# Four places of a Perceiver layer kernel's order changed: an early load of z, an earlier bias add, two VectorE steps at the end of a stage

## The chip, the cores and the metric

The kernel runs on one core of a Trainium2 chip. The metric is the device time of one execution in microseconds. Over 3 runs it took 1048.39 us in the median (1047.91 to 1049.01). The core has five engines that work side by side and meet only at semaphores: TensorE (PE, matrix products), VectorE (DVE), ScalarE (ACT), GpSimd (POOL) and SyncE (SP, which here only issues DMAs). Each engine takes its own instructions strictly in the order in which they are written: one that waits holds up all behind it on its engine.

## The reference, cut to what matters

2048 tokens (32 sequences of 64) with 512 features go through three residual steps:

```python
x = x + xattn(layernorm(x), ctx, mask)         # stage x: cross attention to 256 context tokens
x = x + attn(layernorm(x), wq_a, ..., wo, wo_b)  # stage m: latent attention, 16 heads, causal
x = x + ffn(layernorm(x), up, down, expert, ...) # stage f: squared relu, experts, layernorm

# attn, the step that the change touches
q  = rmsnorm(x @ wq_a.T + b_a) @ wq_b.T + b_b    # per head 128 plain + 64 rotary columns
kv, k_pe = split(x @ wkv_a.T + b); kv = rmsnorm(kv)
q_pe = q_pe * cos + rotate_half(q_pe) * sin
scores = (q_nope @ wkv_b_k @ kv.T + q_pe @ k_pe.T) / sqrt(192) + causal mask
out = softmax(scores) @ kv @ wkv_b_v ; return out @ wo.T + wo_b
```

All matrix products of stage m keep fp32 accuracy by splitting each operand into a high part (rounded to fp32r) and a low part (the rest), and doing three products for one (`mm3`, L44 to L46).

## The kernel before

Stage x leaves its result x1 and the latent vector z of every token in DRAM. Stage m works in 4 **groups** of 512 tokens (4 tiles of 128), and in each group over 4 **units** of 4 heads; unit u = 4g + n is the n-th of group g, and there are 16 (U = 15 is the last). Every engine has its own written list for a unit, called a slot, and the engines' slots overlap like this:

- **PE**, slot u: `q_unit(u)` (four query products of 9 matmuls into two banks `b_z`; the third head needs the first head's bank drained: `q_done`), then `project(u-2, i)` for the tiles i = 0 to 3 (12 matmuls each into `b_score`, `b_prob`, `b_score`, `b_prob`; tile 2 needs the residual add of tile 0 done, which frees its bank), then `weigh(u-1)` (probabilities times kv, needs `pT_lo`), `scores(u)` (needs the rotary queries `qpe_done`), and `rope_half(u+1)`, the rotary queries of the next unit.
- **ACT**, slot u: `exp(u-1)` (L900), then `q_part` for four heads (L883, this drains the query banks), `probs(u-1)` (L889, the high part of the probabilities), `out(u-1)` (L895).
- **DVE**, slot u: `shift(u-1)` (row maxima and subtraction, L989 to L1001, needs `masked`), `rotate(u, 1)`, `invert(u-1)` (row sums, L989 to L1009), `turn_probs(u-1)` (L985), `probs(u-1)` (the low part, L938), the residual adds of unit u-2 (L1017), `out(u-1, 1)`, `turn_scores(u)` (L978), `out(u-1, 0)`, at n = 0 `values(g)` (kv_lo, L938), and `rotate(u+1, 0)` (L952).
- **POOL**, slot u: `mask(u-1)` (L831, adds the causal mask to the scores), `rope_add(u, 0)` (L820), `norm(u-1)` (L837), `rope_add(u, 1)`. At n = 2 `bias_x1(g)` (L825, four adds of wo_b to x1 of the group) stands between `norm` and `rope_add(u, 1)`; the residual adds of the group need it.
- **SP**, slot u: `swap(u)`, eight DMAs of 64 KB in two halves that exchange 32-row blocks of `m_by_sin` into `m_swapped` (L781), which `rope_add` and the next `rotate` need. Then, at n = 2 (in the last group at n = 0, where it is the next stage's load of x2), `load_z(g+1)`: eight DMAs, four of 288 KB and four of 32 KB (L718, L719). At n = 1 of groups 1 to 3: `store_x2(g-1)` (L772), which waits for the last residual add of the group before, and then `load_x1(g)` (L785) into the same tile, four DMAs of 256 KB.

So the tile `m_x` is shared by successive groups: it is stored and loaded again between the residual adds of two groups. All these DMAs leave from SP, through one hardware queue.

The last units of stage m are written out by hand together with the first steps of stage f (function `program`). There `m["out"](U - 1, ...)`, `m["turn_scores"](U)`, `m["probs"](U)` and f's `square` and `split_weights` are steps of DVE; PE's `project(2, U-1, i)` needs all four `out` splits of unit U-1, and its `weigh(G, U)` needs `pT_lo` of unit U and two `relu` of ACT.

Of the kernel before, what the change touches and what calls it, by code (L numbers as in the profile page):

```python
# [663 lines left out]
def stage_m(nc, ctx, A, scratch, mem, banks, w, x):  # L664
# [92 lines left out]
    def sync(sp):  # L757

        def load_tables():
            sp.dma_start(cos[:], A["rope_cos_turned"]).then_inc(s["tables"], 16)  # L760
            sp.dma_start(sin[:], A["rope_sin_turned"]).then_inc(s["tables"], 16)
            sp.dma_start(wo_b[:], bcast_rows(A["L0_attn_wo_b"])).then_inc(s["tables"], 16)

        def first_z():
            for par in range(2):
                sp.wait_ge(x["s"][f"z_stored{par}"], 32)
            load_z(sp, 0)

        def store_x2(g):
            sp.wait_ge(s["x2_done"], T4 * UNITS * (g + 1))  # L770
            for c in range(PARTS):
                sp.dma_start(x2_t[g, c], x1[part(c)]).then_inc(s["x2_stored"], 16)  # L772

        def swap(u):

            for m in range(HU // 2):
                sp.wait_ge(s["by_sin"], 2 * u + m + 1)
                sp.wait_ge(s["qpe_done"], 2 * u + m)
                for quad in range(4):
                    to, of = slice(32 * quad, 32 * quad + 32), slice(32 * (quad ^ 1), 32 * (quad ^ 1) + 32)  # L780
                    sp.dma_start(swapped[to], by_sin[of]).then_inc(s["swapped"], 16)  # L781

        def load_x1(g):
            for c in range(PARTS):
                sp.dma_start(x1[part(c)], x1_t[g, c]).then_inc(s["x1_loaded"], 16)  # L785

        def slot(g, n, u, z_read):
            swap(u)
            if n == (2 if has_next(g) else 0):
                sp.wait_ge(s["kv_lo"], g + 1)  # L790
                sp.wait_ge(s["k_turned1"], g + 1)
                if has_next(g):
                    load_z(sp, g + 1)
                else:
                    z_read()
            if n == 1 and runs(g, n, UNITS):
                store_x2(g - 1)
                sp.wait_ge(s["x2_stored"], 16 * PARTS * g)
                load_x1(g)

        def groups(z_read):
            load_x1(0)
            slots(sp, lambda g, n, u: slot(g, n, u, z_read))

        return dict(load_tables=load_tables, first_z=first_z, groups=groups, swap=swap, store_x2=store_x2)

    def gpsimd(pool):
        q = nc.gpsimd
        q.memset(causal[:], 0.0).then_inc(s["setup"], 1)
        pool.wait_ge(s["setup"], 1)  # L810
        for c in range(PARTS):
            rows = causal[part(c)].rearrange("p (h k) -> p h k", k=QB)
            q.affine_select(out=rows, in_=rows, compare_op=ALU.is_ge, fill=-BIG, base=0,
                            pattern=[[0, HU], [-1, QB]], channel_multiplier=1).then_inc(s["consts"], 1)
        pool.wait_ge(s["consts"], PARTS)

        def rope_add(u, m):
            pool.wait_ge(s["by_cos"], 2 * u + m + 1)
            pool.wait_ge(s["swapped"], 64 * (2 * u + m + 1))
            q.tensor_tensor(qpe[:, m], qpe[:, m], swapped[:], ALU.add).then_inc(s["qpe_done"], 1)  # L820

        def bias_x1(g):
            pool.wait_ge(s["x1_loaded"], 16 * PARTS * (g + 1))
            for j in range(T4):
                q.tensor_tensor(x1[:, j], x1[:, j], wo_b[:], ALU.add).then_inc(s["x1_biased"], 1)  # L825

        def mask(u):

            pool.wait_ge(s["s_turned"], 2 * (u + 1))
            own = sc[:].rearrange("p (b w n) -> p b w n", b=2, w=3)[:, :, 0::2]  # L830
            q.tensor_tensor(own, own, causal[:].unsqueeze(1).unsqueeze(1).broadcast_to([P, 2, 2, HU * QB]),  # L831
                            ALU.add).then_inc(s["masked"], 1)

        def norm(u):
            pool.wait_ge(s["inverted"], u + 1)
            e = sc[:].rearrange("p (n k) -> p n k", k=QB)
            q.tensor_tensor(e, e, rs[:].rearrange("p b w h -> p (b w h)").unsqueeze(2).broadcast_to([P, BLOCKS, QB]),  # L837
                            ALU.mult).then_inc(s["normed"], 1)

        def slot(g, n, u):  # L840
            if runs(g, n, 1):
                mask(u - 1)
            rope_add(u, 0)
            if runs(g, n, 1):
                norm(u - 1)
            if n == 2:
                bias_x1(g)
            rope_add(u, 1)

        def groups():  # L850
            pool.wait_ge(s["tables"], 48)
            slots(pool, slot)

        return dict(groups=groups, rope_add=rope_add, mask=mask, norm=norm)
# [957 lines left out]
def program(nc, A, scratch, out):  # L1812
# [3 lines left out]
    with ExitStack() as ctx:  # L1816
# [137 lines left out]
        @block.vector  # L1954
        def _(dve):
            x, w, m = X["vector"](dve), weights.vector(dve), M["vector"](dve)
            x["latent_var"](L - 3)
            x["turned1_lo"](L - 1, 1 - L % 2)
            x["latent_kv"](L - 3, 1 - L % 2)
            x["bias"](L - 2, L % 2)  # L1960
            w["bias"]()
            x["residual"](L)
            w["keys_lo"](0)
            w["keys_lo"](1)
            x["bias"](L - 1, 1 - L % 2)
            x["latent_var"](L - 2)
            x["turned1_lo"](L, L % 2)
            x["latent_kv"](L - 2, L % 2)
            w["keys_lo"](2)
            w["keys_lo"](3)  # L1970
            x["latent_var"](L - 1)
            w["keys_lo"](4)
            x["latent_kv"](L - 1, 1 - L % 2)
            x["bias"](L, L % 2)
            for f in range(5, 8):
                w["keys_lo"](f)
            x["latent_var"](L)
            for f in range(8, 10):
                w["keys_lo"](f)
            x["latent_kv"](L, L % 2)  # L1980
            for f in range(10, weights.KEY_FILLS):
                w["keys_lo"](f)
            for j in range(8):
                w["values_lo"](j)
            m["latent"](0, 0)
            m["latent"](0, 1)
            w["values_lo"](8)
            m["latent"](0, 2)
            m["latent"](0, 3)
            for j in range(9, HEADS - weights.LATE):  # L1990
                w["values_lo"](j)
            m["tables"]()
            dve.wait_ge(weights.s["q_bias"], 1)
            f = F["vector"](dve)
            m["groups"](w["values_lo"], lambda j: f["first_var"](0, j))
            m["shift"](U - 1)
            dve.wait_ge(M["s"]["x1_biased"], PAIRS)
            f["norm0"](0, 0)
            m["invert"](U - 1)
            m["rotate"](3, U, 1)  # L2000
            m["turn_probs"](U - 1)
            f["turned"](0, 0)
            f["norm0"](0, 1)
            m["residual"](G, U - 2, 0)
            f["turned"](0, 1)
            f["norm0"](0, 2)
            m["residual"](G, U - 2, 1)
            m["probs"](U - 1)
            f["turned"](0, 2)
            f["norm0"](0, 3)  # L2010
            m["residual"](G, U - 2, 2)
            f["turned"](0, 3)
            m["residual"](G, U - 2, 3)
            f["split_weights"](0)
            m["out"](U - 1, 1)
            m["out"](U - 1, 0)
            m["turn_scores"](U)
            f["split_weights"](1)
            m["residual"](G, U - 1, 0)
            m["shift"](U)  # L2020
            m["residual"](G, U - 1, 1)
            m["invert"](U)
            m["residual"](G, U - 1, 2)
            f["split_weights"](2)
            m["turn_probs"](U)
            f["split_weights"](3)
            m["probs"](U)
            f["square"](0, 0)
            m["residual"](G, U - 1, 3)
            f["square"](0, 1)  # L2030
            m["out"](U, 1)
            m["out"](U, 0)
            f["square"](0, 2)
            m["residual"](G, U, 0)
            f["split_weights"](4)
            for i in range(1, 4):
                m["residual"](G, U, i)
            for c in range(3, 16):
                f["chunk"](0, c)
                if 4 <= c < 12:  # L2040
                    f["split_weights"](c + 1)
            f["tail"](0)
            f["groups"]()
# [141 lines left out]
```

## Time and profile before

| what | value |
|---|---|
| median of 3 runs | 1048.39 us (1047.91 to 1049.01) |
| the profiled execution | 1049.01 us, its span 1047.2 us (1.8 us lie outside it) |
| PE busy | 97% of the span |
| DVE, ACT, POOL busy | 48%, 31%, 29% |
| chain that ended last | PE 86%, DVE 4%, DMA 3%, issue 3%, SP's queue 2% |
| mean granted clock of PE | 0.997 |

The span runs from the first to the last instruction of the profiled execution. The engines' shares show how full each is; the chain follows the end of the program back from releaser to released, and its shares say on whom the time hangs. Times below are in us from the start of the span. Stage m lies at about 177 to 650 us, a unit takes 27.3 us in the middle of it, and the first PE work of units 5 and 6 stands at 302.8 and 330.1 us. PE is pipelined: the duration in a matmul's row (0.39 us) is longer than the distance to the next (0.23 us).

### The profile page before, as it was taken

The numbers are of one execution on the slowest core, as the hardware profiler recorded it, in microseconds if no ns is written. First come the engines' busy times: TensorE is split into PE (matmuls) and PEld (weight loads), VectorE is DVE, ScalarE is ACT, GpSimd is POOL, SyncE is SP. The second block draws the span as 40 slices with busy tenths as digits, with TensorE's granted clock in tenths as the row PEclk, the third lists the DMA queues.
The fourth block names the chain that finished last, engine by engine and source line by source line (L and its number), as shares of the span: only waits on it lengthen the run. The fifth ranks groups of instructions, "written<-read, shape, count | busy, mean of one in ns | idle before, by whom it ended". The sixth has DMA issues, their size and how long they took to land.

```text
span 1047.2 us, 19174 instructions
## 1 busy us (share of the span) xinstructions
PE 1016.7 (97%) x7617; PEld 830.5 (79%) x7617; DVE 502.6 (48%) x946; ACT 327.8 (31%) x598; POOL 299.5 (29%) x347
## 2 busy tenths in 40 slices
PE   5999999999999999999999999999999999999997
PEld 2677786788888788878887887888888888888885
DVE  3666557555554555535555674442512342243114
ACT  3566546322322232222222242442322132213220
POOL 2343363342220412232223311421331134204312
PEclk9999999999999999999999999999999999999999
DMA  9999974130004300250024243500020002000101
GB/s 358 413 419 401 383 298 126 33 71 22 22 21 92 76 15 19 62 106 21 21 62 101 62 161 82 181 1 1 1 81 1 1 1 81 1 1 1 41 1 41
DMA packets 41532, 101.60 MB, mean 97 GB/s; under 512 B 7465, under 2 KB 11844, under 8 KB 36964
## 3 DMA queue, kind: packets, MB, share of 16 engines
q1 hardware_dynamic: 39716, 96.82, 27.8%
q10 hardware_dynamic: 1728, 3.54, 0.9%
q8 instruction: 63, 1.03, 0.4%
q14 instruction: 25, 0.20, 0.1%
HBM read 74.65 MB, written 17.30 MB: 88 GB/s over the span
## 4 chain that ended last, share of the span: by engine, by line
PE 86%; DVE 4%; DMA 3%; issue 3%; SPq 2%; POOL 1%; ACT 1%; DVEq 0%; POOLq 0%; ACTq 0%
PE b_z L44 7%; PE b_z L46 7%; PE b_z L45 7%; PE b_turn L44 4%; PE b_turn L45 4%; PE b_turn L46 4%; PE b_score L44 4%; PE b_score L46 4%; PE b_score L45 4%; PE b_prob L46 4%; PE b_prob L44 4%; PE b_prob L45 4%; PE b_read L45 3%; PE b_read L44 3%; PE b_read L46 3%
## 5 line engine op out<-in xcount | busy, mean ns | idle before, releaser
L1540 POOL TENSOR_TENSOR f_hT_lo<-f_h,f_hT_hi 128x512 fp32r<-128x512 f32 x64 | 82.0, 1281 | 241.5 <-ACT f_hT_hi L1595 233.0
L1656 DVE TENSOR_TENSOR f_h<-f_h 128x512 f32<-128x512 f32 x64 | 45.4, 710 | 152.9 <-ACT f_h L1588 152.9
L831 POOL TENSOR_TENSOR m_sc<-m_sc,m_causal 128x512 f32<-128x512 f32 x16 | 22.0, 1378 | 194.9 <-DVE m_sc L978 194.9
L820 POOL TENSOR_TENSOR m_qpe<-m_qpe,m_swapped 128x512 f32<-128x512 f32 x32 | 41.7, 1303 | 121.9 <-DMA m_swapped<-m_by_sin 121.9
L44 PE MATMUL b_z<-m_zT_lo,m_wq_hi 128*128 128x512 f32 x192 | 74.8, 390 | 0.0
L46 PE MATMUL b_z<-m_zT_hi,m_wq_hi 128*128 128x512 f32 x192 | 74.7, 389 | 0.0
L45 PE MATMUL b_z<-m_zT_hi,m_wq_lo 128*128 128x512 f32 x192 | 74.7, 389 | 0.0
L883 ACT ACTIVATE m_qT<-b_z,m_q_bias 128x512 f32<-128x512 f32 x64 | 43.9, 686 | 64.0 <-PE b_z L46 59.0
L44 PE MATMUL b_score<-m_wvo_lo,m_oT_hi 128*128 128x512 f32 x128 | 51.5, 403 | 5.8 <-DVE m_x L1017 5.5
L1595 ACT CAST f_hT_hi<-f_h 128x512 fp32r<-128x512 f32 x64 | 39.8, 622 | 55.2 <-DVE f_h L1656 55.2
L46 PE MATMUL b_score<-m_wvo_hi,m_oT_hi 128*128 128x512 f32 x128 | 50.6, 395 | 0.0
L44 PE MATMUL b_prob<-m_wvo_lo,m_oT_hi 128*128 128x512 f32 x128 | 50.6, 395 | 0.0
L45 PE MATMUL b_score<-m_wvo_hi,m_oT_lo 128*128 128x512 f32 x128 | 50.5, 395 | 0.0
L44 PE MATMUL b_z<-f_down_lo,f_hT_hi 128*128 128x512 f32 x128 | 50.4, 394 | 0.0
L46 PE MATMUL b_z<-f_down_hi,f_hT_hi 128*128 128x512 f32 x128 | 49.9, 390 | 0.0
L44 PE MATMUL b_turn<-f_xnT_lo,f_up_hi 128*128 128x512 f32 x128 | 49.9, 390 | 0.0
L45 PE MATMUL b_read<-f_xnT_hi,f_up_lo 128*128 128x512 f32 x128 | 49.9, 390 | 0.0
L46 PE MATMUL b_prob<-m_wvo_hi,m_oT_hi 128*128 128x512 f32 x128 | 49.9, 390 | 0.0
L46 PE MATMUL b_read<-f_xnT_hi,f_up_hi 128*128 128x512 f32 x128 | 49.9, 390 | 0.0
L44 PE MATMUL b_read<-f_xnT_lo,f_up_hi 128*128 128x512 f32 x128 | 49.8, 389 | 0.0
L45 PE MATMUL b_prob<-m_wvo_hi,m_oT_lo 128*128 128x512 f32 x128 | 49.8, 389 | 0.0
L45 PE MATMUL b_z<-f_down_hi,f_hT_lo 128*128 128x512 f32 x128 | 49.8, 389 | 0.0
(278 smaller groups left out, 2798.9 us busy)
## 6 DMA issues: line engine op xcount, KB each, us to landing
x_ctx_in<-ctx_rows_dram SPq DMA_DIRECT2D x16, 1024.0 KB, 14.6
x_ctxT<-ctx_turned_dram SPq DMA_DIRECT2D x15, 1024.0 KB, 14.4
m_swapped<-m_by_sin SPq DMA_DIRECT2D x128, 64.0 KB, 2.0
m_raw<-attn_raw_dram SPq DMA_DIRECT2D x6, 768.0 KB, 10.8
m_z_in<-z_scratch SPq DMA_DIRECT2D x16, 288.0 KB, 4.1
x_x_all<-x_dram SPq DMA_DIRECT2D x16, 256.0 KB, 15.0
m_x<-x_scratch SPq DMA_DIRECT2D x16, 256.0 KB, 4.9
x_scratch<-m_x SPq DMA_DIRECT2D x16, 256.0 KB, 4.0
```

Source lines behind the costliest of these rows:

```text
L44: nc.tensor.matmul(out, lh, rl, start=first, stop=False)
L45: nc.tensor.matmul(out, ll, rh, start=False, stop=False)
L46: return nc.tensor.matmul(out, lh, rh, start=False, stop=last)
L820: q.tensor_tensor(qpe[:, m], qpe[:, m], swapped[:], ALU.add).then_inc(s["qpe_done"], 1)
L831: q.tensor_tensor(own, own, causal[:].unsqueeze(1).unsqueeze(1).broadcast_to([P, 2, 2, HU * QB]), ALU.add).then_inc(s["masked"], 1)
L883: a.activation(qT[:, h], b_q[h % 2][:], ACT.Identity, bias=q_bias[:, HU * n + h:HU * n + h + 1]).then_inc(s["q_done"], 1)
L1540: q.tensor_tensor(hT_lo[k % 6][:], h[:, k % 2], hT_hi[k % 6][:].bitcast(F32), ALU.subtract).then_inc(s["h_lo"], 1)
L1595: a.copy(hT_hi[k % 6][:], h[:, k % 2]).then_inc(s["h_hi"], 1)
L1656: v.tensor_tensor(h[:, k % 2], h[:, k % 2], h[:, k % 2], ALU.mult).then_inc(s["squared"], 1)
```

## The change

Three sorts of edits: SP loads the z of the next group at n = 0 of a group instead of n = 2; POOL does `bias_x1(g)` at the end of slot n = 1 instead of inside slot n = 2; and in DVE's list at the end of stage m `turn_scores(U)` goes ahead of `out(U-1, 0)`, and `probs(U)` goes behind `square(0, 0)` and the last residual add of unit U-1. No instruction is added or removed, and the last group's SP order stays as it was.

```diff
--- before.py
+++ after.py
@@ -786,7 +786,7 @@
 
         def slot(g, n, u, z_read):
             swap(u)
-            if n == (2 if has_next(g) else 0):
+            if n == 0:
                 sp.wait_ge(s["kv_lo"], g + 1)
                 sp.wait_ge(s["k_turned1"], g + 1)
                 if has_next(g):
@@ -843,9 +843,9 @@
             rope_add(u, 0)
             if runs(g, n, 1):
                 norm(u - 1)
-            if n == 2:
+            rope_add(u, 1)
+            if n == 1:
                 bias_x1(g)
-            rope_add(u, 1)
 
         def groups():
             pool.wait_ge(s["tables"], 48)
@@ -2013,8 +2013,8 @@
             m["residual"](G, U - 2, 3)
             f["split_weights"](0)
             m["out"](U - 1, 1)
+            m["turn_scores"](U)
             m["out"](U - 1, 0)
-            m["turn_scores"](U)
             f["split_weights"](1)
             m["residual"](G, U - 1, 0)
             m["shift"](U)
@@ -2024,9 +2024,9 @@
             f["split_weights"](2)
             m["turn_probs"](U)
             f["split_weights"](3)
-            m["probs"](U)
             f["square"](0, 0)
             m["residual"](G, U - 1, 3)
+            m["probs"](U)
             f["square"](0, 1)
             m["out"](U, 1)
             m["out"](U, 0)
```

POOL, in the loop over groups 1 and 2; the pieces below begin with the last rope_add of slot n = 1 (L831 the mask, L820 rope_add, L837 norm, L825 the bias on x1, L823 its wait for the load of x1):

```order
 L820 TENSOR_TENSOR m_qpe<-m_qpe,m_swapped 128x512
-L829 ISA
-L831 TENSOR_TENSOR m_sc<-m_sc,m_causal 128x2x2x128
-L818 REGISTER_ALU
-L819 REGISTER_ALU
-L820 TENSOR_TENSOR m_qpe<-m_qpe,m_swapped 128x512
-L837 TENSOR_TENSOR m_sc<-m_sc,m_rs 128x768
 L823 ISA
 L825 TENSOR_TENSOR m_x_160<-m_x_160,m_wo_b 128x512 x4
+L829 ISA
+L831 TENSOR_TENSOR m_sc<-m_sc,m_causal 128x2x2x128
```

The wait for x1 and the four adds now stand ahead of slot n = 2's mask; mask, rope_add and norm follow them.

SP, group 0, before (L785 the load of x1, L781 the swaps, eight per unit, L718 and L719 the loads of z):

```order
L785 DMA m_x_160<-x_scratch 32x4x512 x4
L781 DMA m_swapped<-m_by_sin 32x512 x24
L718 DMA m_z_in<-z_scratch 32x4x576
L719 DMA m_z_in<-z_scratch 32x4x64
L718 DMA m_z_in<-z_scratch 32x4x576
L719 DMA m_z_in<-z_scratch 32x4x64
L718 DMA m_z_in<-z_scratch 32x4x576
L719 DMA m_z_in<-z_scratch 32x4x64
L718 DMA m_z_in<-z_scratch 32x4x576
L719 DMA m_z_in<-z_scratch 32x4x64
L781 DMA m_swapped<-m_by_sin 32x512 x8
```

SP, group 0, now:

```order
L785 DMA m_x_160<-x_scratch 32x4x512 x4
L781 DMA m_swapped<-m_by_sin 32x512 x8
L718 DMA m_z_in<-z_scratch 32x4x576
L719 DMA m_z_in<-z_scratch 32x4x64
L718 DMA m_z_in<-z_scratch 32x4x576
L719 DMA m_z_in<-z_scratch 32x4x64
L718 DMA m_z_in<-z_scratch 32x4x576
L719 DMA m_z_in<-z_scratch 32x4x64
L718 DMA m_z_in<-z_scratch 32x4x576
L719 DMA m_z_in<-z_scratch 32x4x64
L781 DMA m_swapped<-m_by_sin 32x512 x24
```

The eight loads of z moved from behind three units' swaps to behind the first unit's; groups 1 and 2 have the same move.

DVE at the last unit, where its weights are split for stage f (L1645), L938 is a split (`out` or `probs`), L978 turn_scores, L1656 f's square, L1017 a residual add:

```order
 L985 STREAM_TRANSPOSE m_pT<-m_sc 128x768
 L1645 TENSOR_TENSOR f_down_lo<-f_down_raw,f_down_hi 128x2048
-L938 TENSOR_TENSOR m_pT_lo<-m_pT,m_pT_hi 128x768
-L1656 TENSOR_TENSOR f_h<-f_h 128x512
-L1017 TENSOR_TENSOR m_x_160<-b_prob,m_x_160 128x512
+L1656 TENSOR_TENSOR f_h<-f_h 128x512
+L1017 TENSOR_TENSOR m_x_160<-b_prob,m_x_160 128x512
+L938 TENSOR_TENSOR m_pT_lo<-m_pT,m_pT_hi 128x768
 L1656 TENSOR_TENSOR f_h<-f_h 128x512
```

The low part of the last probabilities (`m_pT_lo`) moved behind one square and one residual add. Earlier in the same list:

```order
 L938 TENSOR_TENSOR m_oT_lo<-b_turn,m_oT_hi 128x4x4x32
 L938 TENSOR_TENSOR m_oT_lo<-b_read,m_oT_hi 128x4x4x32
+L978 STREAM_TRANSPOSE m_sc<-b_turn 128x6x64
+L978 STREAM_TRANSPOSE m_sc<-b_free 128x6x64
 L938 TENSOR_TENSOR m_oT_lo<-b_z,m_oT_hi 128x4x4x32 x2
-L978 STREAM_TRANSPOSE m_sc<-b_turn 128x6x64
-L978 STREAM_TRANSPOSE m_sc<-b_free 128x6x64
 L1645 TENSOR_TENSOR f_up_lo<-f_up_raw,f_up_hi 128x4x256
```

The last two of unit U-1's four `out` splits moved behind the two transposes of unit U's scores.

## Rows read from the trace of the kernel before

**Rows 1.** the page, part 1: busy us, share of the span and instructions of each engine.

```profile
PE 1016.7 (97%) x7617; PEld 830.5 (79%) x7617; DVE 502.6 (48%) x946; ACT 327.8 (31%) x598; POOL 299.5 (29%) x347
```

**Rows 2.** the waits of PE: line, what it waited for, us in total, times, longest us.

```profile
PE b_score L44 <- DVE m_x L1017: 5.5, 4, 2.2
...
PE b_score L1343 <- DVE m_wvo_lo L1378: 1.5, 1, 1.5
```

**Rows 3.** timeline, POOL at unit 6: start us, us, line, operation [idle before].

```profile
327.14 1.30 POOL L831 TENSOR_TENSOR m_sc<-m_sc,m_causal 128x512 f32<-128x512 f32 x1 [13.71 <-DVE m_sc L978]
...
342.04 5.72 POOL L825 TENSOR_TENSOR m_x<-m_x,m_wo_b 128x512 f32<-128x512 f32 x4
```

**Rows 4.** timeline, SP around unit 6 (a span of several issues where x4 stands).

```profile
322.89 3.64 SPq L772 DMA_DIRECT2D x_scratch<-m_x  x4
329.68 1.88 SPq L785 DMA_DIRECT2D m_x<-x_scratch  x4
...
342.15 0.33 SPq L718 DMA_DIRECT2D m_z_in<-z_scratch  x1
```

**Rows 5.** issues of 331.2 to 331.6 us: the last DMA of x1; us to landing.

```profile
m_x<-x_scratch SPq DMA_DIRECT2D x1, 256.0 KB, 5.7
```

**Rows 6.** issues of 345.1 to 345.5 us: a late DMA of z; us to landing.

```profile
m_z_in<-z_scratch SPq DMA_DIRECT2D x1, 288.0 KB, 4.7
```

**Rows 7.** timeline, DVE at unit 6.

```profile
322.01 0.69 DVE L1017 TENSOR_TENSOR m_x<-b_prob,m_x 128x512 f32<-128x512 f32 x1 [1.94 <-PE b_prob L46]
...
329.69 0.94 DVE L989 TENSOR_REDUCE m_tops<-m_sc 128x24 f32<-128x768 f32 x1
...
337.63 0.75 DVE L952 SCALAR_TENSOR_TENSOR m_by_sin<-b_read,m_rope_bias,m_sin 128x512 f32<-128x512 f32 x1 [5.72 <-DMA m_swapped<-m_by_sin]
```

**Rows 8.** timeline, ACT at unit 6.

```profile
331.94 0.85 ACT L900 ACTIVATE m_sc<-m_sc 128x768 f32<-128x768 f32 x1 [6.33 <-DVE m_sc L1001]
332.69 0.67 ACT L883 ACTIVATE m_qT<-b_z,m_q_bias 128x512 f32<-128x512 f32 x1
```

**Rows 9.** timeline, PE at unit 6.

```profile
334.20 0.39 PE L44 MATMUL b_z<-m_zT_lo,m_wq_hi 128*128 128x512 f32 x1
...
346.12 0.47 PE L44 MATMUL b_score<-m_wvo_lo,m_oT_hi 128*128 128x512 f32 x1 [2.25 <-DVE m_x L1017]
```

**Rows 10.** timeline, DVE at the first units of groups 0 and 1.

```profile
194.34 0.65 DVE L938 TENSOR_TENSOR m_kv_lo<-m_z_in,m_kv_hi 128x512 fp32r<-128x512 f32 x1
...
200.37 0.75 DVE L952 SCALAR_TENSOR_TENSOR m_by_sin<-b_read,m_rope_bias,m_sin 128x512 f32<-128x512 f32 x1 [1.19 <-DMA m_swapped<-m_by_sin]
...
300.82 0.83 DVE L938 TENSOR_TENSOR m_kv_lo<-m_z_in,m_kv_hi 128x512 fp32r<-128x512 f32 x1
...
306.22 0.75 DVE L952 SCALAR_TENSOR_TENSOR m_by_sin<-b_read,m_rope_bias,m_sin 128x512 f32<-128x512 f32 x1 [1.11 <-DMA m_swapped<-m_by_sin]
```

**Rows 11.** timeline, PE at unit 5.

```profile
316.38 0.39 PE L44 MATMUL b_score<-m_wvo_lo,m_oT_hi 128*128 128x512 f32 x1
```

**Rows 12.** timeline, PE in group 2, at unit 10.

```profile
460.10 0.47 PE L44 MATMUL b_score<-m_wvo_lo,m_oT_hi 128*128 128x512 f32 x1 [2.01 <-DVE m_x L1017]
```

**Rows 13.** the stretch behind that wait: us, busy of each engine, PEclk, DMA share, GB/s.

```profile
460.00:465.00 5.00, 4.90 (x15) 3.89 (x16) 0.66 (x2) 0.00 (x0) 2.95 (x3) 0.66 0.68 132
```

**Rows 14.** timeline, DVE at the last unit.

```profile
613.92 1.28 DVE L938 TENSOR_TENSOR m_oT_lo<-b_z,m_oT_hi 128x512 fp32r<-128x512 f32 x2
615.54 0.58 DVE L978 STREAM_TRANSPOSE m_sc<-b_turn 128x384 f32<-128x384 f32 x1 [0.33 <-PE b_free L1184]
...
629.42 0.94 DVE L938 TENSOR_TENSOR m_pT_lo<-m_pT,m_pT_hi 128x768 fp32r<-128x768 f32 x1
...
632.07 0.69 DVE L1017 TENSOR_TENSOR m_x<-b_prob,m_x 128x512 f32<-128x512 f32 x1 [1.11 <-PE b_prob L46]
```

**Rows 15.** timeline, PE at the last unit.

```profile
615.41 0.50 PE L44 MATMUL b_score<-m_wvo_lo,m_oT_hi 128*128 128x512 f32 x1
...
632.16 0.38 PE L1156 MATMUL b_z<-m_pT_lo,m_kv_hi 32*128 32x256 f32 x2
```

## The prediction

> **What bounds the kernel now.** I read the page first: PE is busy for 1016.7 of 1047.2 us [rows 1], so nearly every microsecond in which PE gets nothing to do is a microsecond of the kernel, and another engine's work costs only where PE ends up waiting for it. The waits of PE come next: in all of stage m they name the residual adds (5.5 us in four waits) and, once, a weight split (1.5 us) [rows 2]. Three of the four waits, of 2.2, 2.0 and 0.8 us, lie at tile 2 of the third unit of groups 1, 2 and 3; the reader is to see the first in [rows 9]: PE could go on only at 346.12. The timelines of the other engines around it say why. The last residual add of group 0 starts at 322.01 [rows 7], SP stores from 322.89 and loads x1 from 329.68 [rows 4], the swaps for the rotary queries queue up behind, and so VectorE's second rotation starts only at 337.63, after 5.72 us of idling [rows 7]. The bias adds of POOL at 342.04 [rows 3] are on the way to the first residual add as well, but only the first of the four.
>
> The questions for each edit are then: which instruction now waits, what stands behind it on its engine, and when PE needs that.
>
> **The bias adds (POOL, groups 1 to 3).** In the slot of unit 5 POOL will sit in its wait for x1 with unit 5's mask behind it. Before, that mask started at 327.14 [rows 3], when x1 had not even been asked for. The last of the four loads is issued at about 331.24 (the span of 1.88 us from 329.68, less the last issue of 0.32) [rows 4] and lands 5.7 us later [rows 5]: 336.9. Four adds follow. In their row they take 5.72 us, beside VectorE's work; at the 1.30 us that POOL's mask, also 128x512, takes [rows 3] they are 5.2, which I take: 342.1. The mask ends at 343.4. The shift takes 2.25 us from its start at 329.69 [rows 7] to the exp at 331.94 [rows 8]: 345.7. On ScalarE the exp stands ahead of the draining of the query banks: 0.75 us, then 0.67 for the first head [rows 8]: 347.1. This head's bank is what PE needs for its third head, whose first matmul started at 334.20 [rows 9]. With 0.1 us for the semaphore PE starts it at 347.2, so it idles for **13.0 us**. It is far outside the cover that unit 6's first two heads give.
>
> The same subtraction in groups 2 and 3, where the load lands 0.4 and 1.6 us earlier against PE's work, gives 12.6 and 11.4: together 37.0. The old waits of 2.2, 2.0 and 0.8 us go: PE resumes at 347.2, reaches tile 2 after 18 + 24 matmuls of 0.227 us (9.5 us), while the first residual add now needs only the q drains, the high and low parts of the probabilities and is due some 9 us after. That is 37.0 − 5.0 = 32.0. Bounds: the adds at 5.72 and a load that is late by 0.5 give +3; a load landing 1 us sooner gives −3.
>
> **The early load of z (SP, groups 0 to 2).** The load waits for kv_lo, which VectorE makes right before the rotation that the next swap needs. In group 1 kv_lo starts at 300.82 and takes 0.83 [rows 10]. Eight issues at 0.5 us (the pitch from 342.15 on [rows 4]) put the last at about 305.3; a late z load lands 4.7 us after its issue [rows 6], at 310.0. The swaps of unit 5 are issued behind it, in the same queue. For the bulk load of x1 the trace shows what follows: the last load landed at 336.9 and the swap's data released VectorE at 337.63 [rows 7], 0.7 later. So the rotation that started at 306.22 [rows 10] starts at about 310.7, 4.4 us late. From such a rotation to PE's tile 2 it took 337.63 to 346.12, 8.5 us [rows 7, 9]: PE resumes at 319.2 instead of 316.38 [rows 11], **2.8 us**; 1.6 us are covered by slack. Group 2 is the same. In group 0 kv_lo starts at 194.34 and the rotation at 200.37 [rows 10]; the same steps delay it by 3.5 us, and PE there already waits for the weight split that VectorE does right behind the low probabilities (1.5 us [rows 2]), so there is no slack: about 3.2. Sum 8.8. If only the issuing delayed the swap (3.4 us, no backlog in the queue) it would be 6; if the swap came as far behind its last bulk issue as with x1 (6.4 us), 11. At the old place nothing is won: the loads at 342.15 stood behind the swaps of their unit and ahead of none that was near.
>
> **The end of the stage (VectorE).** The transposes of the scores start at 615.54 because they wait for PE, and `out(U-1, 0)` was done before in the gap, from 613.92, in 1.28 us [rows 14]. Behind the transposes (1.0 us) it ends at 617.8. PE's next projection needs it and started at 615.41 [rows 15]: 2.4 us. The mask does not come earlier, since the transposes don't. The low part of the last probabilities took 0.94 us from 629.42; it now stands behind the residual add at 632.07, which waits for PE's tile 3 [rows 14]: 632.07 + 0.69 + 0.94 = 633.7 against PE's start of `weigh` at 632.16 [rows 15]: 1.6 us. Together **4.0**, as everything behind each shifts along. Neither can be a gain; each could be at most 0.5 off.
>
> **The clock of TensorE.** After the wait of 2.01 us at unit 10 [rows 12] the granted clock fell to its lower level (1.2 GHz); over the 5 us from 460 the mean is 0.66 of full speed [rows 13], which cost 0.34 × 5 = 1.7 us. After the 2.25 us wait of [rows 9] it did not. I price a stall of 2.8 us and over at one such fall each: six stalls, 10.2 us, less the 1.7 of the fall that goes with its wait: 8.5. The Trainium skill ("TensorE: Matmul & The Clock Gate", section "Part 1: The HAM clock gate") says that the array's clock is halved once the engine has idled and returns only after sustained work. By that rule all six long stalls fall, and the trace's two short waits, one with a fall and one without, leave it open only for the shorter ones.
>
> **Sum.** 32.0 + 8.8 + 4.0 + 8.5 = 53.3 us. Against the profiled execution's own 1049.01 us (span 1047.2 and 1.8 outside) that is 1102.3; this execution stands 0.6 above the median of the runs, so I give **1102**.
>
> **The rivals.**
> - *No fall of the clock at the short stalls.* The wait of 2.25 us without one speaks for it, the one of 2.01 us with one against. The three z stalls then cost 5.1 less: 1097. The range holds it.
> - *z is hidden.* The queue might let the swap's small transfers through beside z. Against it: the swap behind x1 took until 337.63. With the edits of POOL and VectorE alone: 32.0 + 4.0 + 3.4 = 39.4, 1088.
> - *The kernel gets no slower.* The mechanism is the bias leaving the chain at tile 2 of units 6, 10 and 14, and POOL's mask not being held up. It would give back 5.0 us of waits and the 1.7 of clock: 1042 by itself, and with the other edits hidden. The point from which it decides: x1 must have landed 5.2 us ahead of the mask's turn, at 321.9; the store that must precede the load begins at 322.89 [rows 4]. The whole of that round trip would have to be 15 us shorter. It needs something in the program that I misread, such as POOL's wait being met by an earlier load.
> - *More is held up than I follow.* The late swap of unit 6 needs the rope_add that now stands behind the bias, and a longer time at the low clock after a long idle. If each bias stall carried 3 us more, 1111.
>
> **How the numbers follow.** Forecast (1102, own range 1096 to 1107) 0.62; clock at the short stalls 0.15; z hidden 0.08; more held up 0.10; not slower 0.03; the rest 0.02 for something between. The range of 8 in 10 takes in the first two and reaches part of the way to the others: 1090 to 1110. What a measurement can tell from no change is about 0.2%, 2 us. Faster by more than that 0.02, within it 0.01, slower 0.97.
>
> **What the profile afterwards would show.** PE's waits have three new ones of 11 to 13 us at a `b_z` product, released by ScalarE's query drain, in groups 1 to 3, and the waits at tile 2 of those units are gone; POOL's adds of wo_b start at about x1's landing and the mask right behind; three waits of about 3 us, one unit earlier, for the residual add in groups 1 and 2 and for the weight split in group 0; the clock's row shows falls behind each; two waits of 2.4 and 1.6 us at about 670 to 690 us. The prediction is wrong if the mask starts in its old distance to the scores, or if PE's third head does not wait.

## The result: 1105.09 us against 1048.15, and the profile after

The changed kernel took 1105.09 us in the median (1103.42 to 1109.07, 4 runs) against 1048.15 us (1045.5 to 1049.01, 4 runs) of the kernel before. The ratio is 1.0553, with a 95% interval of 1.0520 to 1.0588: 5.5% slower (the quotient of the two medians, 1.0543, lies in that interval). The forecast was 1102, in a range of 1090 to 1110.

The page of the changed kernel: the span, the busy times (part 1), and the chain that ended last (part 4). The first answers to [rows 1].

```profile
span 1102.8 us, 19174 instructions
...
PE 1029.5 (93%) x7617; PEld 839.0 (76%) x7617; DVE 500.9 (45%) x946; ACT 327.4 (30%) x598; POOL 295.4 (27%) x347
...
PE 80%; issue 7%; DVE 4%; DMA 3%; POOL 3%; SPq 2%; ACT 1%; DVEq 0%; POOLq 0%; ACTq 0%
```

The same 7617 matmuls took 12.8 us longer in busy time, nearly all of it at the lower clock (12.1 us, worked out below); the rest of the 55.6 us by which the span grew is idle time of PE. PE's share of the chain fell from 86% to 80%, and "issue" rose from 3% to 7%.

The waits of PE in the changed kernel (line, what it waited for, us in total, times, longest), to be laid beside [rows 2]:

```profile
PE b_z L44 <- ACT m_qT L883: 34.2, 3, 11.9
PE b_score L44 <- DVE m_x L1017: 7.6, 3, 3.9
...
PE b_score L1343 <- DVE m_wvo_lo L1378: 6.1, 1, 6.1
PE b_score L44 <- DVE m_oT_lo L938: 2.6, 2, 2.3
...
PE b_z L1156 <- DVE m_pT_lo L938: 1.7, 1, 1.7
```

The three waits of 11 to 12 us for the query drain are the bias stalls, one in each of groups 1 to 3. The residual adds now hold PE up for 3.9 and 3.3 us in the second units of groups 1 and 2 (and 0.3 us at unit 13), the weight split for 6.1 us where it was 1.5: these are called the z stalls below. Of the last two rows, 2.3 and 1.7 us are new: the end of the stage. The old waits at tile 2 of the third units are gone. Waits in all: 34.2 − 5.0 (bias), 3.9 + 3.3 + 4.6 (z), 2.3 + 1.7 (end): 45.0 us. Summing, over stretches of half a microsecond of stage m, busy time of PE times the missing part of the granted clock gives 13.85 us in the changed kernel and 1.71 before, 12.1 more. Waits and clock make 57.1, against 55.6 of span. Taken over all waits of PE that the two traces list, small ones and stage x included, the waits grew from 23.2 to 66.2 us, so by 43.0 and not by 45.0: the rest were 2.0 us shorter in this execution. With the clock that makes 55.1, and 0.5 us stay open.

### The profile page after: what moved, and what is told of

It reads as the page before. It is cut to its first block, busy times and chain, and to the rows that moved or that the text cites. A ratio compares the mean times of both kernels' runs of the same rounds, so it can differ in the third digit from the quotient of the medians.

```text
span 1102.8 us, 19174 instructions
## 1 busy us (share of the span) xinstructions
PE 1029.5 (93%) x7617; PEld 839.0 (76%) x7617; DVE 500.9 (45%) x946; ACT 327.4 (30%) x598; POOL 295.4 (27%) x347
## 4 chain that ended last, share of the span: by engine, by line
PE 80%; issue 7%; DVE 4%; DMA 3%; POOL 3%; SPq 2%; ACT 1%; DVEq 0%; POOLq 0%; ACTq 0%
PE b_z L44 7%; PE b_z L46 7%; PE b_z L45 7%; PE b_turn L44 4%; PE b_turn L45 4%; PE b_turn L46 4%; PE b_score L44 4%; PE b_score L46 4%; PE b_score L45 4%; PE b_prob L46 4%; PE b_prob L44 4%; PE b_prob L45 4%; PE b_read L45 3%; PE b_read L44 3%; PE b_read L46 3%
## 5 line engine op out<-in xcount | busy, mean ns | idle before, releaser
L1656 DVE TENSOR_TENSOR f_h<-f_h 128x512 f32<-128x512 f32 x64 | 45.4, 710 | 152.9 <-ACT f_h L1588 152.9
L44 PE MATMUL b_z<-m_zT_lo,m_wq_hi 128*128 128x512 f32 x192 | 78.4, 408 | 34.2 <-ACT m_qT L883 34.2
L45 PE MATMUL b_z<-m_zT_hi,m_wq_lo 128*128 128x512 f32 x192 | 77.3, 402 | 0.0
L46 PE MATMUL b_z<-m_zT_hi,m_wq_hi 128*128 128x512 f32 x192 | 77.1, 402 | 0.0
L44 PEld LDWEIGHTS b_z<-m_zT_lo,m_wq_hi 128*128 128x128 f32 x192 | 37.8, 197 | 43.8 <-ACT m_qT L883 35.5
L831 POOL TENSOR_TENSOR m_sc<-m_sc,m_causal 128x512 f32<-128x512 f32 x16 | 21.1, 1316 | 186.4 <-DVE m_sc L978 186.4
L820 POOL TENSOR_TENSOR m_qpe<-m_qpe,m_swapped 128x512 f32<-128x512 f32 x32 | 41.1, 1285 | 110.6 <-DMA m_swapped<-m_by_sin 110.6
L900 ACT ACTIVATE m_sc<-m_sc 128x768 f32<-128x768 f32 x16 | 13.5, 846 | 138.4 <-DVE m_sc L1001 138.4
```

Source lines behind the costliest of these rows:

```text
L44: nc.tensor.matmul(out, lh, rl, start=first, stop=False)
L45: nc.tensor.matmul(out, ll, rh, start=False, stop=False)
L46: return nc.tensor.matmul(out, lh, rh, start=False, stop=last)
L900: a.activation(sc[:], sc[:], ACT.Exp, scale=SCALE).then_inc(s["exped"], 1)
L1656: v.tensor_tensor(h[:, k % 2], h[:, k % 2], h[:, k % 2], ALU.mult).then_inc(s["squared"], 1)
```

## The chain of the bias stall, read in the trace

Group 1 of the changed kernel, timelines of POOL, DVE, ACT and PE in this order (start us, us, line, operation, [idle before <- releaser]); the rows answer to [rows 3, 7, 8, 9]:

```profile
347.37 4.92 POOL L825 TENSOR_TENSOR m_x<-m_x,m_wo_b 128x512 f32<-128x512 f32 x4 [22.61 <-DMA m_x<-x_scratch]
352.24 1.26 POOL L831 TENSOR_TENSOR m_sc<-m_sc,m_causal 128x512 f32<-128x512 f32 x1
...
353.54 0.95 DVE L989 TENSOR_REDUCE m_tops<-m_sc 128x24 f32<-128x768 f32 x1 [12.13 <-POOL m_sc L831]
...
355.86 0.84 ACT L900 ACTIVATE m_sc<-m_sc 128x768 f32<-128x768 f32 x1 [18.62 <-DVE m_sc L1001]
356.61 1.25 ACT L883 ACTIVATE m_qT<-b_z,m_q_bias 128x512 f32<-128x512 f32 x2
...
357.33 0.79 PE L44 MATMUL b_z<-m_zT_lo,m_wq_hi 128*128 128x512 f32 x1 [11.33 <-ACT m_qT L883]
```

POOL idles for 22.61 us until x1 has landed, does the four adds, and only then the mask. VectorE had waited 12.13 us for it, ScalarE's exp 18.62 us for VectorE, and the query drain came right behind the exp. PE's third head starts at 357.33, 11.33 us late. The reader is to see that each engine in the chain is idle before its row, and that the only long idle released by a DMA is POOL's.

## The experiments

The kernel before was run again beside each: 1046.56 us (8 runs) for the first four experiments, 1046.32 (13 runs) for the next four, 1047.05 (9 runs) for the last. Each is compared with its own runs of the kernel before, by the ratio; the microseconds given behind a ratio are the difference of the two medians, where nothing else is said.

### The three parts alone

**The bias adds alone.**

```diff
-            if n == 2:
-                bias_x1(g)
             rope_add(u, 1)
+            if n == 1:
+                bias_x1(g)
```

> Of the change only the bias adds moved to the end of slot n = 1 on POOL. Theory A (the mask of the unit behind is held up by the wait for x1, and with it exp and the query drains on ScalarE): the trace of the changed kernel has three PE waits for the query drain, 34.2 us in all, in place of waits of 5.0 us for the residual add, and 7.4 us lost at the lower clock behind them in place of 1.7: 29.2 + 5.7 = +35, about 1083 us. Rival B (these waits are so long only because the early load of z has delayed the unit before): each of the three waits shrinks by 4 us or more, below +24, under 1072 us. Rival C (nothing is held up, the wait at tile 2 goes): 1042 us.

Measured: 1084.32 us, ratio 1.0357 (1.034 to 1.0374), +37.8. Its waits of PE for the query drain and for group 0's weight split:

```profile
PE b_z L44 <- ACT m_qT L883: 33.9, 3, 11.6
PE b_score L1343 <- DVE m_wvo_lo L1378: 2.3, 1, 2.3
```

33.9 us in three waits, as with the other edits around (34.2): the stalls don't need the early load of z, so rival B falls, and rival C with it. The clock lost 7.6 us, 2.5 behind each wait. Theory A stands, 2.8 us low.

The second row is a cost that no theory had: 2.3 us where the kernel before has 1.5 [rows 2]. In group 0 the load of x1 has long landed, so POOL does not wait for it; its adds run at 207.68 to 213.36, beside VectorE's low part of the probabilities, which stands right ahead of the weight split. That instruction in the kernel before, then here:

```profile
207.29 0.96 DVE L938 TENSOR_TENSOR m_pT_lo<-m_pT,m_pT_hi 128x768 fp32r<-128x768 f32 x1 [1.46 <-ACT m_pT_hi L889]
...
208.00 1.77 DVE L938 TENSOR_TENSOR m_pT_lo<-m_pT,m_pT_hi 128x768 fp32r<-128x768 f32 x1 [1.46 <-ACT m_pT_hi L889]
```

It took 0.8 us longer, as much as PE's wait grew.

**The early load of z alone.**

```diff
-            if n == (2 if has_next(g) else 0):
+            if n == 0:
```

> Of the change only the load of z moved from n = 2 to n = 0 on SP. Theory A (the eight issues and their data stand ahead of the next unit's swap): PE waits of 6.1 - 1.5, 3.9 and 3.3 us (11.8) and three falls of the clock that cost 1.8, 1.6 and 1.5 us, as in the trace of the changed kernel: +16.8, about 1065 us. The prediction's own numbers were 8.8 + 5.1 = +13.9, 1062. Rival B (the load is hidden by itself and hurts only beside the other edits): within 2 us of 1048.

Measured: 1064.08 us, ratio 1.0178 (1.0159 to 1.0197), +17.5. Waits of PE, and around unit 5 the timelines of SP and DVE, which answer to [rows 4, 10]:

```profile
PE b_score L44 <- DVE m_x L1017: 12.3, 6, 3.8
...
PE b_score L1343 <- DVE m_wvo_lo L1378: 4.9, 1, 4.9
```

```profile
306.89 0.34 SPq L718 DMA_DIRECT2D m_z_in<-z_scratch  x1
...
310.94 10.13 SPq L781 DMA_DIRECT2D m_swapped<-m_by_sin  x8
...
306.63 0.74 DVE L952 SCALAR_TENSOR_TENSOR m_by_sin<-b_turn,m_rope_bias,m_sin 128x512 f32<-128x512 f32 x1
...
317.24 0.75 DVE L952 SCALAR_TENSOR_TENSOR m_by_sin<-b_read,m_rope_bias,m_sin 128x512 f32<-128x512 f32 x1 [7.08 <-DMA m_swapped<-m_by_sin]
```

VectorE has made the data of the swap at 307.37 (306.63 + 0.74). But SP is busy with the eight loads and issues the first swap at 310.94, 3.6 us later. The swap's data releases the next rotation at 317.24, 9.9 us after they were made; without a load ahead, in the kernel before, they were made at 302.32 (this row is not shown) and the rotation started at 306.22 [rows 10], 3.9 us later. So the load of z by itself delays the rotation by 6.0 us. PE's new waits are 3.8 and 3.6 us at tile 2 of the second units of groups 1 and 2, and 3.4 at the weight split (4.9 less the old 1.5): 10.8 in all. The other four waits of the first row, 4.9 us, stood in the kernel before too. Rival B falls.

**The end of the stage alone.**

```diff
             m["out"](U - 1, 1)
+            m["turn_scores"](U)
             m["out"](U - 1, 0)
-            m["turn_scores"](U)
...
-            m["probs"](U)
             f["square"](0, 0)
             m["residual"](G, U - 1, 3)
+            m["probs"](U)
```

> Of the change only VectorE's two edits at the end of the stage. Theory A: waits of PE of 2.3 us (out) and 1.7 us (low part of the probabilities) and one fall of the clock behind the first, 1.5 us: +5.5, about 1053.7 us. Without the fall of the clock, which a wait of this length does not always bring, +4.0, 1052. Rival B: what is behind has slack and gives it back, under 1050.

Measured: 1050.34 us, ratio 1.0033 (1.0019 to 1.0047), +3.5 by the ratio. The waits of PE that are new in its trace:

```profile
PE b_score L44 <- DVE m_oT_lo L938: 2.6, 2, 2.3
...
PE b_z L1156 <- DVE m_pT_lo L938: 1.7, 1, 1.7
```

The longest of the first row, 2.3 us, and the second, 1.7, are the two edits; no fall of the clock in this trace. That is theory A's case without the fall, 4.0. Rival B asked for less than 1.9 us over the kernel before, which is just outside the interval of the ratio (2.0 to 4.9 us); it falls by the two waits more than by the time, since both stand in the trace in full and nothing behind them gives them back.

The three ratios add up to 1.0568 where the whole change measured 1.0553 (1.0520 to 1.0588). So the three parts add up: no effect of one on another is seen within what can be measured.

### What in the bias edit costs

**The bias behind the mask.** POOL waits for x1 until the same point, but does the mask of the unit before first; of that unit only the norm is left behind the wait.

```diff
                 mask(u - 1)
+            if n == 2:
+                bias_x1(g)
             rope_add(u, 0)
             if runs(g, n, 1):
                 norm(u - 1)
-            if n == 2:
-                bias_x1(g)
```

> The bias adds at n = 2 directly behind the mask of the unit before, ahead of rope_add and norm. POOL waits for x1 just as in the change, but no longer with the mask behind it. Theory A (the held up mask is what costs): the norm starts 2.9 us late, the three waits at tile 2 grow from 2.2, 2.0 and 0.8 by 2.9 each, 8.7, with falls of the clock behind them (3 to 5): 1055 to 1061 us, and no PE wait for the query drain. Rival B (POOL's wait for x1 costs wherever it stands): as with the bias part of the change, 1080 and more.

Measured: 1057.50 us, ratio 1.0100 (1.0083 to 1.0117), +11.2. Waits of PE, and POOL in group 1:

```profile
PE b_score L44 <- DVE m_x L1017: 10.6, 4, 3.8
```

```profile
338.74 5.05 POOL L825 TENSOR_TENSOR m_x<-m_x,m_wo_b 128x512 f32<-128x512 f32 x4 [7.87 <-DMA m_x<-x_scratch]
343.74 1.28 POOL L820 TENSOR_TENSOR m_qpe<-m_qpe,m_swapped 128x512 f32<-128x512 f32 x1
344.98 1.48 POOL L837 TENSOR_TENSOR m_sc<-m_sc,m_rs 128x768 f32<-128x768 f32 x1
```

The adds start when x1 has landed, at 338.74 here and at 337.35 in the kernel with the bias part of the change. The same wait for x1 on the same engine costs 11.2 us with the norm behind it and 37.8 with the mask behind it: rival B falls. The waits at tile 2 grew less than said (10.6 us in four, where 5.5 + 8.7 was expected), and 1.4 us of waiting for the query drain that the expectation excluded appeared once, at 224.27 in group 0. There POOL does not wait for x1, and its adds (216.91 to 221.95) run beside VectorE's shift, whose last instruction took 2.00 us instead of 0.96:

```profile
220.77 2.00 DVE L1001 TENSOR_TENSOR m_sc<-m_sc,m_mx 128x768 f32<-128x768 f32 x1
```

The shift was 2.4 us longer in all, and exp and drains stand behind it.

**The drains ahead of the exp.** On top of the bias part:

```diff
+            early = 2 if n == 2 else 0
+            for h in range(early):
+                q_part(n, u, h)
             if runs(g, n, 1):
                 exp(u - 1)
-            for h in range(HU):
+            for h in range(early, HU):
                 q_part(n, u, h)
```

> The bias part of the change, with the first two query drains of ScalarE ahead of the exp at n = 2. Theory A (PE's third head waits because the drains stand behind an exp that waits for the mask): these three waits of 11.3 us go, and PE waits at tile 2 instead, since the low part of the probabilities follows the late mask: 8.8 us by the chain exp, rotation, invert, norm, transpose, high and low part, residual add. 7.5 us less than the bias part alone: about 1077 us. Rival B (the order on ScalarE does not matter): 1084. Rival C (with the drains free nothing is held up): under 1055.

Measured: 1077.00 us, ratio 1.0294 (1.0277 to 1.0311). Waits of PE:

```profile
PE b_score L44 <- DVE m_x L1020: 25.8, 4, 8.6
```

No wait for the drain is left, and three waits of about 8.5 us at tile 2 stand in its place (8.8 expected). So the mask's lateness reaches PE in two ways: through ScalarE's order first (33.9 us in three waits), and where that is opened, through the probabilities and the residual add (25.8 less the 0.7 at unit 13). Rivals B and C fall.

### What in the load of z costs

**A quarter of the bytes.** On top of the early load of z. The eight DMAs stay, each with one of the four tiles; the other tiles of z stay old in groups 1 to 3, so the result is not the reference's.

```diff
+            sp.dma_start(z_in[part(c), 0:tiles, 0:ZW], z_t[g, c][:, 0:tiles]).then_inc(z_loaded, 16)
...
-                    load_z(sp, g + 1)
+                    load_z(sp, g + 1, 1)
```

> The early load of z alone, with the eight DMAs loading only the first of the four tiles (a quarter of the bytes; the other tiles of groups 1 to 3 keep old z, so the output is not the reference's). It parts the cost of the load into its issues and its data. With all bytes the rotation of unit 5 came 5.9 us late, 3.6 of them because SP was still issuing. Theory A (both count, about 3.6 to 2.3): the three PE waits shrink by some 2.3, 2.3 and 1.5 us, to +4.6 in all over the kernel before, with up to two falls of the clock: 1051 to 1055 us. Rival B (only the data ahead in the queue counts): under 1049. Rival C (only the issues count): 1062 to 1064 as with all bytes.

Measured: 1060.08 us (1056.69 to 1060.9), ratio 1.0133 (1.0116 to 1.0149), three quarters of what the full load adds (1.0178, 1.0159 to 1.0197; the intervals do not meet). No theory had this: A said at most 1055, C the same as with all bytes, B under 1049. Waits of PE and the rotation of unit 5, released by the swap:

```profile
PE b_score L44 <- DVE m_x L1017: 9.7, 6, 2.4
...
PE b_score L1343 <- DVE m_wvo_lo L1378: 4.6, 1, 4.6
```

```profile
306.60 0.74 DVE L952 SCALAR_TENSOR_TENSOR m_by_sin<-b_turn,m_rope_bias,m_sin 128x512 f32<-128x512 f32 x1
...
315.59 0.75 DVE L952 SCALAR_TENSOR_TENSOR m_by_sin<-b_read,m_rope_bias,m_sin 128x512 f32<-128x512 f32 x1 [5.46 <-DMA m_swapped<-m_by_sin]
```

From the swap's data to the rotation it took 8.3 us (315.59 − 307.34) instead of 9.9 with all bytes and 3.9 without a load ahead, so the delay is 4.4 us here and 6.0 with all bytes. SP is late by the same 3.6 us (first swap at 310.91). The rest is in the swap's own DMAs: the last of its first half, with its time from issue to landing, in the kernel before, here, and with all bytes:

```profile
m_swapped<-m_by_sin SPq DMA_DIRECT2D x1, 64.0 KB, 2.0
...
m_swapped<-m_by_sin SPq DMA_DIRECT2D x1, 64.0 KB, 2.8
...
m_swapped<-m_by_sin SPq DMA_DIRECT2D x1, 64.0 KB, 4.5
```

3.6 + 0.8 makes the 4.4, and 3.6 + 2.5 the 6.0 within 0.1. So both count: the issuing 3.6 us whatever the bytes, and the swap's slower landing 0.8 us behind 320 KB and 2.5 behind 1280 KB. Whether the 0.8 comes with the bytes that are left or with the number of DMAs was not tested. Theory A had the parts of the delay nearly right (3.6 of 5.9) and the time wrong: PE's three waits were still 2.2, 2.4 and 3.1 us, 7.7 in all instead of 4.6, and falls of the clock came on top. In this trace, the fastest of the four runs, the two waits of about 2.3 us brought no fall of the clock; the one of 4.6 us did, and it cost 3.0 us. The other three runs, with a mean clock of 0.991 instead of 0.995, took 3 to 4 us more.

**The load of z at n = 1**, behind that unit's swaps.

```diff
-            if n == (2 if has_next(g) else 0):
+            if n == (1 if has_next(g) else 0):
```

> The load of z behind the swaps of n = 1, ahead of the store of x, all else as before: one unit earlier than before, one later than in the change. Theory A (z costs only where it stands directly ahead of a swap that is due): no PE wait more than before, within 1 us of the kernel before. Rival B (an earlier load of z costs by its transfers, wherever): 1049 us and more.

Measured: 1046.63 us, ratio 1.0006 (0.9996 to 1.0015): no change. This earlier load of z is free: no swap that is due stands directly behind it. Rival B falls, and so does any idea that the change's load was costly by being early.

### A version that beats both

The old waits at tile 2 came from a swap behind a bulk load too, [rows 4, 7]. So the next unit's first half swap was put ahead of it:

```diff
-            swap(u)
+            swap(u, range(1, 2) if n == 2 and runs(g, n, UNITS + 1) else range(HU // 2))
...
                 store_x2(g - 1)
+                swap(u + 1, range(1))
                 sp.wait_ge(s["x2_stored"], 16 * PARTS * g)
                 load_x1(g)
```

> Not a part of the change: the kernel before, with the first half of the next unit's swap issued between the store of the old group's x and the load of the new one (units 6, 10 and 14), so that it no longer stands behind the 1 MB load. Theory A (the old PE waits at tile 2 come from the swap behind the load): the waits of 2.2, 2.0 and 0.8 us and the fall of the clock (1.7) go: -6.7, about 1041.5 us. The load is issued 2.3 us later and lands at about 339.3 in the place where it landed at 336.9; the first bias add is then done by 340.6, 3 us ahead of need. Rival B (the bias adds, not the swap, are the last to come): the PE wait stays or grows, 1048 to 1052.

Measured: 1041.49 us, ratio 0.9952 (0.9935 to 0.9968). Waits of PE for the residual adds in all of the run, and SP, DVE and POOL in group 1:

```profile
PE b_score L44 <- DVE m_x L1018: 0.6, 1, 0.6
```

```profile
329.39 2.44 SPq L781 DMA_DIRECT2D m_swapped<-m_by_sin  x4
332.10 2.03 SPq L785 DMA_DIRECT2D m_x<-x_scratch  x4
...
333.91 0.75 DVE L953 SCALAR_TENSOR_TENSOR m_by_sin<-b_read,m_rope_bias,m_sin 128x512 f32<-128x512 f32 x1 [1.76 <-DMA m_swapped<-m_by_sin]
...
338.81 5.76 POOL L826 TENSOR_TENSOR m_x<-m_x,m_wo_b 128x512 f32<-128x512 f32 x4 [0.45 <-DMA m_x<-x_scratch]
```

The rotation that started at 337.63 in [rows 7] starts at 333.91, and the load, issued 2.4 us later, still lands in time for the adds at 338.81. One wait of 0.6 us is left of 5.5: rival B falls. The gain is 5.1 us, about the 5.0 of waits, though these vary: in the kernel with the end's edits alone, where nothing was changed at these places, the same three waits are 3.4 us. The 1.7 us of a fall of the clock did not come on top. The runs of the kernel before beside it have a mean clock of 0.998 to 0.999, as this kernel has, against 0.997 in the profiled execution with the fall, so that fall is probably not in these runs.

The last wait stood behind stage f's load of x2, in the same manner. With that swap ahead as well:

```diff
+            early = n == 2 and runs(g, n, UNITS + 1) or n == 1 and not has_next(g)
-            swap(u)
+            swap(u, range(1, 2) if early else range(HU // 2))
...
+                    swap(u + 1, range(1))
                     z_read()
...
+                swap(u + 1, range(1))
                 sp.wait_ge(s["x2_stored"], 16 * PARTS * g)
```

> The kernel before with the next unit's first half swap ahead of the load of x1 (as in the run before of this kind, 0.9952 of the kernel before), and in the last group also ahead of stage f's load of x2 (1 MB, one DMA) at unit 12. Theory A (every bulk load that stands ahead of a due swap costs): PE's wait of 0.4 to 0.6 us at tile 2 of unit 13 goes too, 0.5 us less, ratio 0.9947, about 1041 us. Rival B (the load of x2, issued 2.5 us later, makes its layer norm steps late): 1041.5 or more, a wait of PE for them in units 13 to 15.

Measured: 1040.97 us (1040.1 to 1041.17), ratio 0.9943 (0.9929 to 0.9957). No wait of PE for a residual add is left in its trace. The times don't show that this second step is itself a gain over the first (0.9952), since the intervals overlap; the trace shows that the wait is gone. This is the fastest kernel here.

## Why the prediction came out as it did, step by step

- **What bounds the kernel, and which instruction waits for which.** Held. Every stall stood at the instruction that was named, with the releaser that was named: the third head behind the query drain, tile 2 behind the residual add, group 0's weight split, the `out` splits, the low part of the probabilities.
- **The bias adds, 37.0 us of stalls less 5.0.** Measured 34.2 less 5.0. The step was sized too high by 2.8 (13.0, 12.6 and 11.4 against 11.3, 11.9 and 11.0). In group 1 two terms make it up: the four adds took 4.92 us beside an idle VectorE, not 5.2, and x1 landed sooner after the last residual add of the old group, 13.7 us (333.64 to 347.37) instead of the 14.9 read before (322.01 to 336.9). The latter was read from one execution; from the first store to the adds or the landing it was 14.0 us in the kernel before, and 12.9, 13.0 and 13.4 in the changed kernel, the one with the bias edit alone and the one with the bias behind the mask. Group 0 was left out, as x1 has landed there: the kernel with the bias edit alone shows 0.8 us at its weight split, by a VectorE instruction slower beside POOL's adds.
- **The load of z, 8.8 us of waits.** The term was mis-sized: 11.8 in the changed kernel (3.9, 3.3 and 4.6), 10.8 in the one with the load of z alone. The step that failed is that the swap's data release VectorE 0.7 us behind the landing of the last bulk load, carried over from the load of x1. In the changed kernel, the timelines of SP and DVE:

```profile
311.23 0.32 SPq L719 DMA_DIRECT2D m_z_in<-z_scratch  x1
311.74 10.24 SPq L781 DMA_DIRECT2D m_swapped<-m_by_sin  x8
...
318.16 0.75 DVE L952 SCALAR_TENSOR_TENSOR m_by_sin<-b_read,m_rope_bias,m_sin 128x512 f32<-128x512 f32 x1 [7.20 <-DMA m_swapped<-m_by_sin]
```

  and the DMA issued between 311.2 and 311.6 us, with its time to landing:

```profile
m_z_in<-z_scratch SPq DMA_DIRECT2D x1, 32.0 KB, 5.0
```

  The last load of z was issued at 311.23 and landed 5.0 us later, at 316.2, and the rotation that waits for the swap started at 318.16, 1.9 us behind it and 6.1 us later than without the load, where 4.4 was said. A part was given back: 2.2 us of the delay were covered by slack (6.1 against a wait of 3.9), where 1.6 was said. The measure that would have served is the one in the prediction's upper bound, the distance from the last bulk issue: 6.4 us with x1 and 6.9 here (311.23 to 318.16), by which the prediction had 11. The swap's DMAs are still to be issued when the last load has left, and behind the load the last of them took 4.5 us to land instead of 2.0 (the kernel with the load of z alone).
- **The end of the stage, 4.0 us.** Held: measured 2.3 + 1.7 in the changed kernel, and 3.5 us by the time with these edits alone.
- **The clock, 8.5 us.** Measured 12.1. All six stalls of 3 us and more were followed by a fall, as was said, and in the rows behind the first bias stall the lower level, 1.2 GHz, is seen while PE works again (the stretch in us, its length, busy time and count on PE, PEld, DVE, ACT and POOL, then PEclk, DMA share, GB/s):

```profile
358.00:359.00 1.00, 1.00 (x4) 0.81 (x3) 0.56 (x4) 0.00 (x0) 0.30 (x1) 0.50 0.34 82
361.00:362.00 1.00, 1.00 (x6) 0.83 (x5) 0.20 (x1) 0.69 (x1) 0.72 (x1) 1.00 0.00 0
```

  What failed is the price of one fall for all, 1.7 us: behind the bias stalls of groups 2 and 3 a fall cost 2.9 and 3.0 us, and 2.5 behind each in the kernel with the bias edit alone, and a seventh fall (1.5 us) came behind the wait of 2.3 us at the end of the stage. The Trainium skill's rule ("TensorE: Matmul & The Clock Gate", section "Part 1: The HAM clock gate") that the array's clock is halved after idling agrees with the trace for all six stalls of 3 us and over. From this rule the prediction took that all its six stalls fall, those priced at 2.8 and 3.2 us too. They measured 3.3 us and more; with a quarter of z's bytes waits of 2.2 and 2.4 us brought no fall, and one of 2.7 us in the kernel with the bias behind the mask did, so the rule alone did not decide the stalls that were priced close to that.
- **The rivals.** "z is hidden" and "the kernel gets no slower" fell with the experiments on z and on the bias alone. "No fall of the clock at the short stalls" fell for the changed kernel, where the clock fell behind each; with a quarter of z's bytes, at 2.2 to 2.4 us, a run without one was seen. "More is held up than I follow" came true in its smaller half: the low clock did last longer behind two of the three bias stalls, 1.2 and 1.3 us more than priced, but up to the end of the stage no further wait of PE followed them in their groups.

Against the terms of the sum the trace has −2.8 (bias), +3.0 (z), 0.0 (end) and +3.6 (clock). The first hides a part of the others, so 1102 against 1105 is closer than the single terms are: the path of every stall was right, the nearness of the total is in part luck.

## What to carry to other kernels

Before a wait is moved to an earlier place on an engine that works in order, ask what stands behind it and when that was due: here the same wait for the same load cost 37.8 us with the mask behind it, 11.2 with the norm. A bulk load belongs behind the small transfers that are due, not directly ahead of them, and the time for issuing its parts counts beside their bytes: 3.6 of the 6.0 us here. Durations of DMA round trips and of a clock fall read from one execution carried about a microsecond of doubt each here, which a sum over three places triples.

## What the runs showed of the hardware that was not expected

- The granted clock's fall is not a fixed price: 1.5 to 3.0 us of lost matrix time per fall in these traces, at the same level of 1.2 GHz, and after waits of 2.0 to 2.4 us it sometimes came (2.01 us at unit 10 before, 2.3 at the end of the changed kernel) and sometimes did not (2.25 at unit 6 before; the same wait of 2.3 us in the kernel with the end's edits alone).
- Four 128x512 adds of POOL took 4.92 us while VectorE was idle (changed kernel), 5.01 to 5.05 in the kernels with the bias behind the mask and with the drains ahead, and 5.66 to 5.76 beside VectorE's work (changed kernel in group 0, kernel before [rows 3]).
- VectorE was slower beside POOL's adds too: a 128x768 split 1.77 us instead of 0.96 (bias edit alone, group 0), a 128x768 subtraction 2.00 instead of 0.96 (bias behind the mask, group 0). So moving POOL's adds can cost where POOL waits for nothing: 0.8 and 1.4 us of PE's time here.
- Eight small loads of z (80 KB per pair instead of 320) ahead of a swap delayed its data by 4.4 us, of 6.0 with all bytes: 3.6 us while SP issued them, and 0.8 in the swap's own DMAs, which took 2.8 us to land instead of 2.0.
